# Earlier poolings, an earlier softmax for the last groups, and exponentials in place in PSUM, in a target-attention kernel on eight cores

## Chip, cores and metric

One Trainium2 chip, all 8 cores; each runs the same program on an eighth of the users and shares nothing with the others but the chip. The metric is the device time of the slowest core in microseconds. Engines: TensorE (PE), VectorE (DVE), ScalarE (ACT), GpSimd (POOL), SyncE (SP), which only issues transfers here.

## The reference

For each of 1024 users, 200 keys of 128 numbers and a mask:

```python
att_in = jnp.concatenate([qe, keys, qe - keys, qe * keys], axis=-1)   # qe: the user's query at every key
h = jax.nn.relu(att_in @ W1 + b1)          # 512 -> 256
h = jax.nn.relu(h @ W2 + b2)               # 256 -> 128
scores = (h @ W3 + b3)[..., 0]             # 128 -> 1
scores = jnp.where(mask > 0, scores, -10000.0)
probs = jax.nn.softmax(scores, axis=-1) * (mask > 0)
denom = probs.sum(axis=-1, keepdims=True)
probs = jnp.where(denom > 0, probs / jnp.maximum(denom, 1e-12), 0)
user_interest = jnp.einsum('bn,bnd->bd', probs, keys)
```

## The kernel before, in words

A core has 128 users, worked on as 64 pairs; a pair is 400 columns (200 keys of each user). All keys of the core are loaded into SBUF once. The pairs form nine groups, GROUPS = (8, 8, 8, 8, 8, 8, 8, 4, 4); a group's scores stand together in one PSUM bank, four pairs to a row step, one in each quadrant of 32 partitions.

What happens to a pair: VectorE folds the query into weights of its own for each user (`weights`, L539, two instructions). TensorE does layer 1 (L719), ScalarE evicts it with bias and relu (`hidden_layer1`, L443) and casts the high half (`high1`, L452), VectorE makes the low half (`low1`, L556). TensorE does layer 2 as six matmuls of high and low halves (L741; for the last pairs in plain float32), and ScalarE evicts it (`hidden_layer2`, L458; for the first 16 pairs VectorE does it, L565). Scores come for four pairs at once (L759).

What happens to a group: VectorE hides masked scores (`hide_masked`, L581) and finds the top (`find_top`, L587); ScalarE makes two exponentials with their sums (`exponentials`, L475), one for each user of a pair; VectorE multiplies them by the mask and sums them (`sums`, L597), bounds the denominator (`bound_sums`, L605) and inverts it (`invert`, L611). The kept exponentials lie in few partitions and have to be spread over all 128. For groups 0 to 6 SyncE does this through DRAM (`spread_by_dma`): four writes of the kept rows (L352), a wait until they have landed, then four broadcasts of two pairs each, 128x804 floats (L363). Then VectorE pools the keys, two instructions per pair (`pool_keys`, L623), and multiplies by the inverse (`normalise`, L638). Groups 7 and 8 are spread by TensorE (`spread_by_pe`, L782) into PSUM banks, and pooled from there. Of group 6, pair 48 is pooled by VectorE, and pairs 49 to 55 by GpSimd's products (L405) and ScalarE's sums (`sum_products`, L466).

What sets the order: each engine runs one loop `for t in range(STEPS)`, and constants LAG_... say how many steps behind the pair each piece of work stands. In step t VectorE makes the weights of pair t, TensorE does layer 1 of pair t-2 and layer 2 of pair t-5, ScalarE evicts pair t-2 and casts pair t-3. A group's hiding and top follow 8 steps after its last pair, exponentials and sums 9, its first pooling 13 (LAG_POOL); `POOL_STEP` gives one pair's pooling to a step. For the "hurried" groups 5 and 6 score, hiding, exponentials, sums and pooling come a step earlier. Each engine takes its instructions strictly in the order in which the loops wrote them. SyncE takes its transfers in order too: a group's writes, its broadcasts, then the mask of a later group.

Of the kernel before, what the change touches and what calls it, by code (L numbers as in the profile page):

```python
# [48 lines left out]
LAG_SCORE_HURRIED = 6  # L49
# [5 lines left out]
LAG_POOL = 13  # L55

HURRIED_LAG = {LAG_HIDE: 7, LAG_EXPS: 8, LAG_SUMS: 8, LAG_POOL: 12}
HURRIED_GROUPS = 2
# [3 lines left out]
SUMMED_BETWEEN = 2  # L62
MADE_BEFORE = 4
# [5 lines left out]
WARM_SPREAD = 9  # L69
# [22 lines left out]
def target_attention_kernel(nc, keys_t, mask, first, second, w3, b3, out):  # L92
# [17 lines left out]
    FIRST_HURRIED = FIRST_BY_PE - HURRIED_GROUPS  # L110
# [8 lines left out]
    for p in POOLED_BY_DVE:  # L119
        g = GROUP_OF[p]  # L120
        if g < FIRST_BY_PE:
            lag = HURRIED_LAG[LAG_POOL] if g >= FIRST_HURRIED else LAG_POOL
            POOL_STEP[p] = max(GROUP_LAST[g] + lag, *(step + 1 for step in POOL_STEP.values()), 0)

    SCORE_STEP = {p: p + (LAG_SCORE if GROUP_OF[p] < FIRST_HURRIED else LAG_SCORE_HURRIED)
                  for p in range(QUADRANTS - 1, N_PAIRS - 1, QUADRANTS)}
    BEFORE_SCORES = range(FIRST_PAIR_BY_PE, FIRST_PAIR_BY_PE + 2)
    AFTER_TOP = range(FIRST_PAIR_BY_PE + 2, GROUP_START[-1])


    LATE_MASKED_STEP = {FIRST_BY_PE: N_PAIRS - 1, FIRST_BY_PE + 1: N_PAIRS}
    LATE_HIDE_STEP = {FIRST_BY_PE: N_PAIRS + 2}
    LATE_SUMS_STEP = {FIRST_BY_PE: N_PAIRS + 3}
# [15 lines left out]
    with ExitStack() as ctx:  # L149
# [6 lines left out]
        def sem(name):  # L156
# [33 lines left out]
        exps = sb("exps", [P, 2, 2, N_KEYS])  # L190


# [4 lines left out]
        exp_sum = sb("exp_sum", [P, 2, 2])  # L197
# [6 lines left out]
        layer1_ps = psum("layer1_ps", [P, LAYER1_BUFS, HALVES, 512])  # L204
        layer2_ps = psum("layer2_ps", [P, LAYER2_BUFS, 512])
        score_ps = psum("score_ps", [P, SCORE_BUFS, 512])
# [40 lines left out]
        inverse_spread = sem("inverse_spread")  # L247
        normalised = sem("normalised")
        pooled_done = sem("pooled_done")
        products_done = sem("products_done")  # L250
# [3 lines left out]
        late_banks = [*(layer1_ps[:, b, h] for b in range(LAYER1_BUFS) for h in range(HALVES)),  # L254
                      *(layer2_ps[:, b] for b in range(LAYER2_BUFS)), score_ps[:, 1], score_ps[:, 0]]
        assert len(late_banks) >= N_PAIRS - FIRST_PAIR_BY_PE
# [15 lines left out]

        def groups_at(t, lag):

            return [g for g in range(FIRST_BY_PE)
                    if GROUP_LAST[g] + (HURRIED_LAG.get(lag, lag) if g >= FIRST_HURRIED else lag) == t]

# [21 lines left out]

        def wait_pooled(eng, pair):  # L300
# [10 lines left out]
        def inverses_of(g):  # L311

            if g == N_GROUPS - 1:
                return layer1_ps[:, :, :, 0:2].rearrange("p a h n -> p (a h) n")
# [12 lines left out]
        def rows_of(dram, g, q):  # L327

            first_pair = GROUP_START[g]
            return dram[first_pair:first_pair + GROUPS[g]].rearrange("(r q) n -> q r n", q=QUADRANTS)[q]  # L330

        @block.sync
        def _(sp):
# [5 lines left out]
            def load_mask(g):  # L339
                m = g % MASK_BUFS  # L340

                wait(sp, kept_done, g - MASK_BUFS + 1)
                for q in range(QUADRANTS):
                    sp.dma_start(mask_int[QUADRANT * q:QUADRANT * q + GROUPS[g] // QUADRANTS, m], rows_of(mask, g, q)
                                 ).then_inc(mask_loaded[m], 16)

            def spread_by_dma(g):
# [3 lines left out]
                for q in range(QUADRANTS):  # L351
# [4 lines left out]
                sp.wait_ge(kept_written, 16 * QUADRANTS * (g + 1))  # L356
# [42 lines left out]
        def _(pool):  # L399
# [19 lines left out]
        def _(act):  # L419
# [50 lines left out]
            def exponentials(g):  # L470

                act.wait_ge(minus_top_done, g + 1)
                wait(act, denominator_done, g - 1)
                for s in range(2):
                    nc.scalar.activation(exps[:, g % 2, s], score_ps[:, g % SCORE_BUFS, users(s)], ACT.Exp,  # L475
                                         bias=minus_top[:, g % 2, s:s + 1], accum_out=exp_sum[:, g % 2, s:s + 1]
                                         ).then_inc(exps_done, 1)

            for t in range(STEPS):
                for g in groups_at(t, LAG_EXPS):  # L480
                    exponentials(g)
                for pair in pairs_at(t, LAG_SPLIT1):
                    if pair < SPLIT_AT_ONCE and pair not in HIGH_STEP and pair in SPLIT:
                        high1(pair)
                for pair in pairs_at(t, LAG_HIDDEN1):
# [4 lines left out]
                for pair in pairs_at(t, LAG_HIDDEN2):  # L490
                    if pair in HIDDEN2_BY_ACT:
                        hidden_layer2(pair)
                for g in due(LATE_HIDE_STEP, t):
                    exponentials(g)
            for pair in BY_ACT[:SUMMED_BETWEEN]:
                sum_products(pair)
            exponentials(N_GROUPS - 1)
            for pair in BY_ACT[SUMMED_BETWEEN:]:
# [3 lines left out]
        def _(dve):  # L502
# [65 lines left out]
            def find_masked(g):  # L568

                dve.wait_ge(mask_loaded[g % MASK_BUFS], 16 * QUADRANTS * (g // MASK_BUFS + 1))  # L570
# [18 lines left out]

            def sums(g):  # L590

                if g >= 2:
                    dve.wait_ge(kept_written, 16 * QUADRANTS * (g - 1))
                for s in range(2):

                    dve.wait_ge(exps_done, 2 * g + s + 1)
                    last = nc.vector.scalar_tensor_tensor(  # L597
                        out=kept[:, g % 2, users(s)], in0=mask_int[:, g % MASK_BUFS, users(s)], scalar=0.0,
                        in1=exps[:, g % 2, s], op0=ALU.is_gt, op1=ALU.mult, accum_out=kept_sum[:, s:s + 1])
                last.then_inc(kept_done, 1)  # L600

            def bound_sums(g):

                dve.wait_ge(kept_done, g + 1)
                nc.vector.scalar_tensor_tensor(out=denominator[:], in0=exp_sum[:, g % 2], scalar=LEAST_DENOMINATOR,  # L605
# [6 lines left out]

            def pool_keys(pair):
                g = GROUP_OF[pair]
                if g < FIRST_BY_PE:
                    wait_spread(dve, pair)
                    weights_of_keys = spread_of(pair)
                else:

                    dve.wait_ge(spread_done, pair + 1 - FIRST_PAIR_BY_PE)  # L620
                    weights_of_keys = late_banks[pair - FIRST_PAIR_BY_PE][:, 0:W]
                for s in range(2):
                    last = nc.vector.scalar_tensor_tensor(  # L623
                        out=weights_of_keys[:, users(s)], in0=keys[:, pair, users(s)], scalar=1.0,
                        in1=weights_of_keys[:, users(s)], op0=ALU.mult, op1=ALU.mult,
                        accum_out=pooled[:, 2 * pair + s:2 * pair + s + 1])
# [223 lines left out]
```

## Time and profile before

| | |
|---|---|
| median of 3 runs | 197.33 us (197.31 to 197.88) |
| the profiled execution | 197.07 us |
| its span on core 7, the slowest | 195.3 us |
| spans of the cores | 191.6 to 195.3 us |
| mean granted TensorE clock | 0.985 to 0.995 |
| busy on core 7: PE, DVE, ACT, POOL | 184.7, 176.1, 170.2, 7.8 us |
| busy share: PE, DVE, ACT, POOL | 95%, 90%, 87%, 4% |
| chain that ended last | PE 82%, DMA 8%, POOL 2%, ACT 2%, issue 2%, DVE 1% |

A span is the time from a core's first instruction to its last; the 1.8 us between the execution's time and the span of core 7 lie outside what the profile shows. TensorE, VectorE and ScalarE are all busy for most of the span, so what matters is where one of them waits for another. In rows of a time line the first number is the start in us from the beginning of the span and the second the duration; instructions of an engine overlap at their ends, so a duration is somewhat longer than the distance from one start to the next.

### The profile page before, as it was taken

To read this page: it belongs to the slowest core of one execution; us is meant where nothing else is said; L and a number is where in the kernel's file an instruction comes from. 1 tells how busy PE (TensorE), PEld (TensorE's weight loads), DVE (VectorE), ACT (ScalarE), POOL (GpSimd) and SP (SyncE) were. 2 spreads that over 40 slices of the span, in tenths; PEclk is the share of its full clock that TensorE was granted. 3 is DMA by queue.
4 is the path that set the end of the run, shared out by engine and by line. 5 is a ranking of instruction groups with operands and counts; after the bars stand their busy time and mean duration, and the time that the engine had idled before them with its cause. 6 is when DMAs were issued, how large, how long until landed. Compare 5 with 4: busy or idle time off the path is not lost.

```text
span 195.3 us, 3695 instructions; the slowest of 8 cores (191.6 to 195.3 us)
## 1 busy us (share of the span) xinstructions
PE 184.7 (95%) x1077; PEld 165.9 (85%) x1077; DVE 176.1 (90%) x536; ACT 170.2 (87%) x433; POOL 7.8 (4%) x12
## 2 busy tenths in 40 slices
PE   7499999999999999999999999999999999999960
PEld 7389998989898998989898989988998989898430
DVE  0479998999989999899999999999999999988785
ACT  3159997979789899989999899989998999898575
POOL 2000000000000000000000000000000000000173
PEclk9879999999999999999999999999999999999997
DMA  6899999997370005700170028200760075002740
GB/s 134 231 284 299 333 330 343 337 328 232 69 273 4 0 6 76 264 0 5 44 291 5 7 27 201 117 3 3 88 254 3 3 138 204 0 0 30 178 149 3
DMA packets 7892, 25.86 MB, mean 132 GB/s; under 512 B 1480, under 2 KB 2240, under 8 KB 7872
## 3 DMA queue, kind: packets, MB, share of 16 engines
q1 hardware_dynamic: 7728, 25.41, 44.6%
q10 hardware_dynamic: 144, 0.20, 0.6%
q8 instruction: 9, 0.15, 0.3%
q14 instruction: 11, 0.09, 0.1%
HBM read 25.46 MB, written 0.16 MB: 131 GB/s over the span
## 4 chain that ended last, share of the span: by engine, by line
PE 82%; DMA 8%; POOL 2%; ACT 2%; issue 2%; DVE 1%; SPq 1%; POOLq 0%; ACTq 0%; DVEq 0%
PE layer_ps L719 44%; PE layer_ps L741 32%; PE score_ps L759 6%; DMA spread<-kept_dram 4%; DMA first_sb<-first 4%; POOL spread L405 2%; ACT hidden L443 1%; PE layer_ps L705 1%; DMA kept_dram<-kept 1%; POOLq L149 0%; SPq L352 0%; ACT spread L466 0%; DVE kept L597 0%; DVE spread L623 0%; ACT exps L475 0%
## 5 line engine op out<-in xcount | busy, mean ns | idle before, releaser
L443 ACT ACTIVATE hidden<-layer_ps,biases 128x200 f32<-128x200 f32 x256 | 92.5, 494 | 10.4 <-PE layer_ps L719 10.3
L719 PE MATMUL layer_ps<-keys,user_weights 128*128 128x200 f32 x512 | 99.6, 339 | 0.3 <-ACT hidden L443 0.3
L719 PEld LDWEIGHTS layer_ps<-keys,user_weights 128*128 128x128 f32 x512 | 88.7, 192 | 10.0 <-issue 6.7
L556 DVE TENSOR_TENSOR hidden_low<-hidden,hidden_high 128x800 fp32r<-128x800 f32 x62 | 61.3, 988 | 1.0 <-ACT hidden_high L452 0.8
L452 ACT CAST hidden_high<-hidden 128x800 fp32r<-128x800 f32 x61 | 57.7, 946 | 0.6
L539 DVE SCALAR_TENSOR_TENSOR user_weights<-first_sb,key_weights 128x256 f32<-128x256 f32 x128 | 56.0, 480 | 0.8 <-PE layer_ps L719 0.8
L741 PE MATMUL layer_ps<-hidden_high,w_high 128*128 128x400 f32 x124 | 51.5, 416 | 0.0
L741 PE MATMUL layer_ps<-hidden_low,w_high 128*128 128x400 f32 x124 | 42.8, 345 | 0.0
L741 PE MATMUL layer_ps<-hidden_high,w_low 128*128 128x400 f32 x124 | 42.7, 344 | 0.0
L458 ACT ACTIVATE hidden<-layer_ps,second_sb 128x400 f32<-128x400 f32 x48 | 33.5, 697 | 1.5 <-PE layer_ps L741 1.5
L623 DVE SCALAR_TENSOR_TENSOR spread<-keys,spread 128x200 f32<-128x200 f32 x98 | 31.7, 363 | 0.8 <-DMA spread<-kept_dram 0.8
L741 PEld LDWEIGHTS layer_ps<-hidden_high,w_high 128*128 128x128 f32 x124 | 23.4, 189 | 0.7 <-issue 0.7
L741 PEld LDWEIGHTS layer_ps<-hidden_high,w_low 128*128 128x128 f32 x124 | 23.4, 189 | 0.0
L741 PEld LDWEIGHTS layer_ps<-hidden_low,w_high 128*128 128x128 f32 x124 | 23.3, 188 | 0.0
L759 PE MATMUL score_ps<-hidden,w_window 128*32 128x400 f32 x128 | 14.1, 511 | 0.0
L405 POOL TENSOR_TENSOR spread<-spread,keys 128x400 f32<-128x400 f32 x7 | 6.5, 955 | 183.9 <-DVE spread L623 182.8
L565 DVE TENSOR_SCALAR hidden<-layer_ps,second_sb 128x400 f32<-128x400 f32 x16 | 10.1, 633 | 1.9 <-PE layer_ps L741 1.1
L597 DVE SCALAR_TENSOR_TENSOR kept<-mask_int,exps 128x200 f32<-128x200 int32 x18 | 6.4, 384 | 2.9 <-ACT exps L475 2.8
L623 DVE DVE_READ_ACCUMULATOR spread<-keys,spread 128x1 f32 x98 | 8.3, 84 | 0.0
L475 ACT ACTIVATE exps<-score_ps,minus_top 128x200 f32<-128x200 f32 x18 | 7.7, 444 | 0.0
L466 ACT ACTIVATE spread<-spread 128x200 f32<-128x200 f32 x14 | 5.0, 362 | 2.7 <-POOL spread L405 2.7
L759 PEld LDWEIGHTS score_ps<-hidden,w_window 128*32 128x32 f32 x128 | 2.5, 108 | 4.6 <-issue 4.6
(45 smaller groups left out, 63.6 us busy)
## 6 DMA issues: line engine op xcount, KB each, us to landing
keys<-keys_t SPq DMA_DIRECT2D x15, 800.0 KB, 17.4
spread<-kept_dram SPq DMA_DIRECT2D x28, 402.0 KB, 7.5
keys<-keys_t SPq DMA_DIRECT2D x3, 200.0 KB, 7.7
first_sb<-first SPq DMA_DIRECT2D x1, 576.0 KB, 6.9
mask_int<-mask SPq DMA_DIRECT2D x28, 3.1 KB
kept_dram<-kept SPq DMA_DIRECT2D x28, 3.1 KB
keys<-keys_t ACTq DMA_DIRECT2D x1, 200.0 KB, 7.1
second_sb<-second SPq DMA_DIRECT2D x1, 129.5 KB, 7.3
```

What stands on the lines that cost most here:

```text
L405: nc.gpsimd.tensor_tensor(spread_of(pair), spread_of(pair), keys[:, pair], ALU.mult).then_inc(products_done, 1)
L443: last = nc.scalar.activation(hidden1[:, b, h, users(s)], layer1_ps[:, ps, h, users(s)], ACT.Relu, bias=biases[:, h, user:user + 1])
L452: nc.scalar.copy(hidden1_high[:, b], hidden1[:, pair % HIDDEN1_BUFS]).then_inc(high1_by_act, 1)
L458: nc.scalar.activation(hidden2[:, pair % HIDDEN2_BUFS], layer2_ps[:, pair % LAYER2_BUFS, 0:W], ACT.Relu, bias=b2_sb[:, 0:1]).then_inc(hidd ...
L475: nc.scalar.activation(exps[:, g % 2, s], score_ps[:, g % SCORE_BUFS, users(s)], ACT.Exp, bias=minus_top[:, g % 2, s:s + 1], accum_out=exp ...
L539: last = nc.vector.scalar_tensor_tensor(out=user_weights[:, b, s], in0=w1_prod, scalar=queries[:, user:user + 1], in1=key_weights[:], op0= ...
L556: nc.vector.tensor_tensor(hidden1_low[:, b], hidden1[:, pair % HIDDEN1_BUFS], hidden1_high[:, b].bitcast(F32), ALU.subtract).then_inc(low1 ...
L565: nc.vector.tensor_scalar(hidden2[:, b], layer2_ps[:, pair % LAYER2_BUFS, 0:W], b2_sb[:, 0:1], 0.0, ALU.add, ALU.max).then_inc(hidden2_by_ ...
L623: last = nc.vector.scalar_tensor_tensor(out=weights_of_keys[:, users(s)], in0=keys[:, pair, users(s)], scalar=1.0, in1=weights_of_keys[:, ...
L719: last = nc.tensor.matmul(layer1_ps[:, ps, h, users(s)], user_weights[:, b, s, h * P:(h + 1) * P], keys[:, pair, users(s)], start=True, st ...
L741: last = nc.tensor.matmul(layer2_ps[:, ps, 0:W], w[:, h], x[:, h], start=(n == 0), stop=(n == len(parts) - 1))
L759: last = nc.tensor.matmul(score_ps[QUADRANT * q:QUADRANT * (q + 1), g % SCORE_BUFS, 0:W], w3_window[:, MOST_ROWS - 1 - row:MOST_ROWS - 1 - ...
```

## The change

- **Poolings a step earlier.** LAG_POOL goes from 13 to 12 for the groups that are not hurried.
- **Three hurried groups.** Groups 5, 6 and 7 are hurried, and by more: in the last pair's step the score goes ahead of layer 2 (`HURRIED_SCORE_STEP`), hiding and top stand 6 steps after the last pair and at the end of the step's low half, ahead of the next weights, exponentials and sums 7 steps, pooling 10 where the queue of poolings allows.
- **Exponentials in place.** `exponentials` writes over the scores in PSUM (`exp_bank`), with the sums in the two columns behind (`exp_sums`); `sums` reads PSUM. TensorE's next score into a bank waits for the denominator instead of the exponentials.
- **Row-wise transfers.** Masks are loaded and kept rows written by one transfer for each row step of four pairs (`row_step`, `row_pairs`): two for a group of eight where there were four.
- **Group 7's spread first.** `spread_last_but_one` stands ahead of the layer 2 of the last pair (`layer2_last`), which is done in two halves of 200 columns.
- **The last four pairs in two halves.** Scores (`score_last`), eviction, hiding, top (`hide_last`, `find_last_top`), exponentials and spread (`spread_last`) of group 8 are done per user half; all eight poolings of group 7 (`pool_late`) go ahead of the first hiding.
- **GpSimd's products** run seven in a row, with no stop after the fourth; ScalarE sums one pair of them ahead of the last exponentials and six behind them (two and five before). Nine warming matmuls ahead of the last spread become four.

VectorE, from group 2's reciprocal (L611, in the change L664) to the first pooling of that group; the line of the poolings is L623, in the change L667; those of group 1 stand in between, up to the normalisation (L638, in the change L696). Before:

```order
L611 RECIPROCAL kept<-denominator 128x2
L556 TENSOR_TENSOR hidden_low<-hidden,hidden_high 128x800
L539 SCALAR_TENSOR_TENSOR user_weights<-first_sb,key_weights 128x256 x2
L623 SCALAR_TENSOR_TENSOR spread,pooled<-keys,spread 128x200 x2
L556 TENSOR_TENSOR hidden_low<-hidden,hidden_high 128x800
L539 SCALAR_TENSOR_TENSOR user_weights<-first_sb,key_weights 128x256 x2
L623 SCALAR_TENSOR_TENSOR spread,pooled<-keys,spread 128x200 x2
L556 TENSOR_TENSOR hidden_low<-hidden,hidden_high 128x800
L539 SCALAR_TENSOR_TENSOR user_weights<-first_sb,key_weights 128x256 x2
L623 SCALAR_TENSOR_TENSOR spread,pooled<-keys,spread 128x200 x2
L556 TENSOR_TENSOR hidden_low<-hidden,hidden_high 128x800
L638 TENSOR_TENSOR pooled<-pooled,spread 128x16
```

and with the change:

```order
L664 RECIPROCAL kept<-denominator 128x2
L593 TENSOR_TENSOR hidden_low<-hidden,hidden_high 128x800
L576 SCALAR_TENSOR_TENSOR user_weights<-first_sb,key_weights 128x256 x2
L667 SCALAR_TENSOR_TENSOR spread,pooled<-keys,spread 128x200 x2
L593 TENSOR_TENSOR hidden_low<-hidden,hidden_high 128x800
L576 SCALAR_TENSOR_TENSOR user_weights<-first_sb,key_weights 128x256 x2
L667 SCALAR_TENSOR_TENSOR spread,pooled<-keys,spread 128x200 x2
L593 TENSOR_TENSOR hidden_low<-hidden,hidden_high 128x800
L696 TENSOR_TENSOR pooled<-pooled,spread 128x16
```

Between the reciprocal and the normalisation of group 1, behind which the group's own poolings begin, stand two pairs' poolings instead of three.

ScalarE, the end of the program: evictions of layer 2 (L458; with the change L481, and L529 for the halves of the last pair), exponentials (L475; L501) and sums of GpSimd's products (L466; L489). Before:

```order
L458 ACTIVATE hidden<-layer_ps,second_sb 128x400 x2
L475 ACTIVATE exps,exp_sum<-score_ps,minus_top 128x200 x2
L458 ACTIVATE hidden<-layer_ps,second_sb 128x400 x2
L466 ACTIVATE spread,pooled<-spread 128x200 x4
L475 ACTIVATE exps,exp_sum<-score_ps,minus_top 128x200 x2
L466 ACTIVATE spread,pooled<-spread 128x200 x10
```

and with the change:

```order
L481 ACTIVATE hidden<-banks,second_sb 128x400
L501 ACTIVATE banks<-banks,minus_top 128x200 x2
L481 ACTIVATE hidden<-banks,second_sb 128x400 x2
L529 ACTIVATE hidden<-banks,second_sb 128x200 x2
L489 ACTIVATE spread,pooled<-spread 128x200 x2
L501 ACTIVATE banks<-banks,minus_top 128x200 x2
L489 ACTIVATE spread,pooled<-spread 128x200 x12
```

Group 7's exponentials stand one eviction earlier, and twelve sums instead of ten follow the last exponentials.

The diff, cut to its core:

```diff
-LAG_POOL = 13
-HURRIED_LAG = {LAG_HIDE: 7, LAG_EXPS: 8, LAG_SUMS: 8, LAG_POOL: 12}
-HURRIED_GROUPS = 2
+LAG_POOL = 12
+LAG_SCORE_HURRIED = 6
+LAG_HIDE_HURRIED = 6
+LAG_EXPS_HURRIED = 7
+LAG_SUMS_HURRIED = 7
+LAG_POOL_HURRIED = 10
+HURRIED_GROUPS = 3
...
-SUMMED_BETWEEN = 2
-MADE_BEFORE = 4
+SUMMED_BETWEEN = 1
+EVICTED_FIRST_AT = (63, 64)
+POOLED_BEFORE_SCORES = 4
...
-WARM_SPREAD = 9
+WARM_SPREAD = 4
...
+        def exp_bank(g, s):
+            return score_ps[:, s if g == N_GROUPS - 1 else g % SCORE_BUFS]
+        def exp_sums(g):
+            return score_ps[:, :, W] if g == N_GROUPS - 1 else score_ps[:, g % SCORE_BUFS, W:ROW]
...
+        def row_step(tile, buf, r):
+            return tile[r:r + (QUADRANTS - 1) * QUADRANT + 1:QUADRANT, buf]
+        def row_pairs(dram, g, r):
+            first_pair = GROUP_START[g] + r * QUADRANTS
+            return dram[first_pair:first_pair + QUADRANTS]
...
                 sp.wait_ge(inverse_done, g + 1)
-                for q in range(QUADRANTS):
-                    sp.dma_start(rows_of(kept_dram, g, q),
-                                 kept[QUADRANT * q:QUADRANT * q + GROUPS[g] // QUADRANTS, g % 2]
-                                 ).then_inc(kept_written, 16)
+                for r in range(GROUPS[g] // QUADRANTS):
+                    sp.dma_start(row_pairs(kept_dram, g, r), row_step(kept, g % 2, r)).then_inc(kept_written, 16)
...
-            pool.wait_ge(inverse_done, FIRST_BY_PE + 1)
+            pool.wait_ge(low1_by_dve, len(SPLIT))
             wait_pooled(pool, BY_ACT[0] - 1)
-            for pair in BY_ACT[:MADE_BEFORE]:
-                products(pair)
-            pool.wait_ge(inverse_done, N_GROUPS)
-            for pair in BY_ACT[MADE_BEFORE:]:
+            for pair in BY_ACT:
                 products(pair)
...
-                    nc.scalar.activation(exps[:, g % 2, s], score_ps[:, g % SCORE_BUFS, users(s)], ACT.Exp,
-                                         bias=minus_top[:, g % 2, s:s + 1], accum_out=exp_sum[:, g % 2, s:s + 1]
-                                         ).then_inc(exps_done, 1)
+                    scores = exp_bank(g, s)[:, users(s)]
+                    nc.scalar.activation(scores, scores, ACT.Exp, bias=minus_top[:, g % 2, s:s + 1],
+                                         accum_out=exp_sums(g)[:, s:s + 1]).then_inc(exps_done, 1)
...
+            def hide_last(s):
+                g = N_GROUPS - 1
+                dve.wait_ge(scores_done, N_PAIRS // QUADRANTS + s)
...
+            def pool_late(pair, s):
+                g = GROUP_OF[pair]
+                at = pair - GROUP_START[g]
+                last_group = g == N_GROUPS - 1
+                dve.wait_ge(spread_done, GROUPS[FIRST_BY_PE] * last_group * (1 + s) + at + 1)
+                pool_user(pair, s, late_bank(at, last_group and s == 1)).then_inc(pooled_late, 1)
...
-                for g in due(LATE_HIDE_STEP, t):
+                for g in due(HURRIED_HIDE_STEP, t):
                     hide_masked(g)
                     find_top(g)
-            for pair in BEFORE_SCORES:
-                pool_keys(pair)
-            hide_masked(N_GROUPS - 1)
-            find_top(N_GROUPS - 1)
-            pool_keys(AFTER_TOP[0])
+            for pair in LAST_BUT_ONE[:POOLED_BEFORE_SCORES]:
+                for s in range(2):
+                    pool_late(pair, s)
+            hide_last(0)
+            find_last_top(0)
...
+            hide_last(1)
+            find_last_top(1)
+            normalise(FIRST_BY_PE)
...
-                    wait(pe, exps_done, 2 * (g - SCORE_BUFS + 1))
+                    wait(pe, kept_done, 2 * (g - SCORE_BUFS + 1))
+                    wait(pe, denominator_done, g - SCORE_BUFS + 1)
...
                 for pair in pairs_at(t, LAG_LAYER1):
                     layer1(pair)
+                for pair in due(HURRIED_SCORE_STEP, t):
+                    score(pair)
                 for pair in pairs_at(t, LAG_LAYER2):
-                    layer2(pair)
+                    if pair < N_PAIRS - 1:
+                        layer2(pair)
...
-            for pair in range(FIRST_PAIR_BY_PE, GROUP_START[-1]):
-                spread_by_pe(pair)
-            score(N_PAIRS - 1)
+            spread_last_but_one()
+            for s in range(2):
+                layer2_last(s)
+            for s in range(2):
+                score_last(s)
...
-            for pair in range(GROUP_START[-1], N_PAIRS):
-                spread_by_pe(pair)
-            spread_last_inverses()
+            for s in range(2):
+                spread_last(s)
```

## Rows read from the trace of the kernel before

**Rows 1.** Cores: span and mean granted TensorE clock.

```profile
core 2: 194.7 us, clock 0.985
...
core 7: 195.3 us, clock 0.985
```

**Rows 2.** Chain of waits of core 7, 60 to 110 us: start, us, what.

```profile
63.16 1.55 PE layer_ps L719 x8
...
75.51 1.10 PE layer_ps L741 x6
...
94.75 0.81 PE score_ps L759 x8
...
105.55 0.81 PE score_ps L759 x8
```

**Rows 3.** Time line of core 7, VectorE: start, us, operation, idle time before it.

```profile
64.33 0.48 DVE L539 SCALAR_TENSOR_TENSOR user_weights<-first_sb,key_weights 128x256 f32<-128x256 f32 x1
...
79.42 0.37 DVE L623 SCALAR_TENSOR_TENSOR spread<-keys,spread 128x200 f32<-128x200 f32 x1 [0.50 <-DMA spread<-kept_dram]
...
85.45 0.88 DVE L539 SCALAR_TENSOR_TENSOR user_weights<-first_sb,key_weights 128x256 f32<-128x256 f32 x2
...
91.00 0.17 DVE L611 RECIPROCAL kept<-denominator 128x2 f32<-128x2 f32 x1
...
97.32 0.36 DVE L623 SCALAR_TENSOR_TENSOR spread<-keys,spread 128x200 f32<-128x200 f32 x1
...
99.95 0.36 DVE L623 SCALAR_TENSOR_TENSOR spread<-keys,spread 128x200 f32<-128x200 f32 x1
...
105.96 0.48 DVE L539 SCALAR_TENSOR_TENSOR user_weights<-first_sb,key_weights 128x256 f32<-128x256 f32 x1
```

**Rows 4.** Time line of core 7, SyncE, group 2's writes and broadcasts.

```profile
91.20 1.35 SPq L352 DMA_DIRECT2D kept_dram<-kept  x4
93.53 2.60 SPq L363 DMA_DIRECT2D spread<-kept_dram  x4
```

**Rows 5.** Line L363, core 7, groups 1 to 4: issue to landing of four broadcasts.

```profile
DMA to landing us min/median/max: 6.1/7.7/8.7
...
DMA to landing us min/median/max: 5.8/7.4/8.3
...
DMA to landing us min/median/max: 6.3/7.6/8.4
...
DMA to landing us min/median/max: 6.8/7.9/8.7
```

**Rows 6.** Line L363, core 3, group 2.

```profile
DMA to landing us min/median/max: 4.6/6.8/7.6
```

**Rows 7.** Time line of core 7, VectorE, around group 5's top.

```profile
146.52 0.87 DVE L539 SCALAR_TENSOR_TENSOR user_weights<-first_sb,key_weights 128x256 f32<-128x256 f32 x2
...
147.98 0.57 DVE L587 TENSOR_REDUCE minus_top<-score_ps 128x2 f32<-128x400 f32 x1
```

**Rows 8.** Time line of core 7, ScalarE, the same stretch.

```profile
148.70 0.43 ACT L443 ACTIVATE hidden<-layer_ps,biases 128x200 f32<-128x200 f32 x1 [0.61 <-PE layer_ps L719]
```

**Rows 9.** Time line of core 7, TensorE, group 7's spread.

```profile
183.56 0.96 PE L782 MATMUL layer_ps<-kept,first_rows 32*128 32x402 f32 x8
```

**Rows 10.** Time line of core 7, VectorE, the tail.

```profile
184.54 0.37 DVE L623 SCALAR_TENSOR_TENSOR layer_ps<-keys,layer_ps 128x200 f32<-128x200 f32 x1
...
185.80 0.63 DVE L581 COPY_PREDICATED_SCALAR score_ps<-masked,masked_score 128x400 f32 x1
...
186.96 0.36 DVE L623 SCALAR_TENSOR_TENSOR layer_ps<-keys,layer_ps 128x200 f32<-128x200 f32 x1
...
193.24 0.17 DVE L638 TENSOR_TENSOR pooled<-pooled,spread 128x16 f32<-128x16 f32 x1
```

**Rows 11.** Time line of core 7, ScalarE, the tail.

```profile
187.48 0.41 ACT L475 ACTIVATE exps<-score_ps,minus_top 128x200 f32<-128x200 f32 x1
...
188.29 0.36 ACT L466 ACTIVATE spread<-spread 128x200 f32<-128x200 f32 x1
```

More of the change, by code:

```diff
@@ L48 @@
 LAG_SCORE = 7
-LAG_SCORE_HURRIED = 6
 LAG_MASKED = 5
@@ L484, in _ @@
                         high1(pair)
+                for g in due(HURRIED_EXPS_STEP, t):
+                    exponentials(g)
+                for pair in pairs_at(t, LAG_HIDDEN2):
+                    if pair in HIDDEN2_BY_ACT and t in EVICTED_FIRST_AT:
+                        hidden_layer2(pair)
                 for pair in pairs_at(t, LAG_HIDDEN1):
@@ L611, in invert, with pool_user @@
                 nc.vector.reciprocal(kept[:, g % 2, W:ROW], denominator[:]).then_inc(inverse_done, 1)
-            def pool_keys(pair):
-                g = GROUP_OF[pair]
[L615 to L626, printed above, removed]
-                last.then_inc(pooled_done, 1)
+            def pool_user(pair, s, weights_of_keys):
+                return nc.vector.scalar_tensor_tensor(
+                    out=weights_of_keys[:, users(s)], in0=keys[:, pair, users(s)], scalar=1.0,
+                    in1=weights_of_keys[:, users(s)], op0=ALU.mult, op1=ALU.mult,
+                    accum_out=pooled[:, 2 * pair + s:2 * pair + s + 1])
@@ L648, in _ @@
                     make_first_rows()
-                for g in groups_at(t, LAG_HIDE):
+                for g in due(HIDE_STEP, t):
                     hide_masked(g)
                     find_top(g)
+                for pair in due(POOL_STEP, t):
+                    if t in HURRIED_SUMS_STEP.values() or t >= N_PAIRS:
+                        pool_keys(pair)
+                for g in due(HURRIED_SUMS_STEP, t):
+                    sums(g)
+                    bound_sums(g)
+                    invert(g)
                 for pair in due(HIGH_STEP, t):
@@ L684, in _ @@
             invert(N_GROUPS - 1)
-            for pair in AFTER_TOP[1:]:
-                pool_keys(pair)
-            normalise(FIRST_BY_PE)
-            for pair in range(GROUP_START[-1], N_PAIRS):
-                pool_keys(pair)
+            for s in range(2):
+                for pair in range(GROUP_START[-1], N_PAIRS):
+                    pool_late(pair, s)
             normalise(N_GROUPS - 1)
@@ L786, in spread_last_inverses, with layer2_last @@
[L786 to L794 removed]
+            def layer2_last(s):
+                pair = N_PAIRS - 1
+                wait_hidden2(pe, pair - LAYER2_BUFS + s)
+                for h in range(HALVES):
+                    last = nc.tensor.matmul(layer2_ps[:, 1 - s, users(s)], w2_sb[:, h],
+                                            hidden1[:, pair % HIDDEN1_BUFS, h, users(s)],
+                                            start=(h == 0), stop=(h == HALVES - 1))
+                last.then_inc(layer2_done, 1)
@@ new lines, in score_last @@
+            def score_last(s):
+                pe.wait_ge(hidden2_by_act, len(HIDDEN2_BY_ACT) + s)
+                if s == 1:
+                    pe.wait_ge(inverse_done, FIRST_BY_PE + 1)
+                for q in range(QUADRANTS):
+                    last = nc.tensor.matmul(score_ps[QUADRANT * q:QUADRANT * (q + 1), s, users(s)],
+                                            w3_window[:, MOST_ROWS - 1:MOST_ROWS - 1 + QUADRANT],
+                                            hidden2[:, (GROUP_START[-1] + q) % HIDDEN2_BUFS, users(s)],
+                                            start=True, stop=True)
+                last.then_inc(scores_done, 1)
@@ new lines, in spread_last_but_one @@
+            def spread_last_but_one():
+                pe.wait_ge(inverse_done, FIRST_BY_PE + 1)
+                pe.wait_ge(first_rows_ready, QUADRANTS)
+                pe.wait_ge(hidden1_done, N_PAIRS)
+                for q in range(QUADRANTS):
+                    rows = slice(QUADRANT * q, QUADRANT * (q + 1))
+                    nc.tensor.matmul(late_bank(q, False)[:, 0:ROW], first_rows[rows, :], kept[rows, FIRST_BY_PE % 2],
+                                     start=True, stop=True).then_inc(spread_done, 1)
@@ new lines, in spread_last @@
+            def spread_last(s):
+                if s == 0:
+                    pe.wait_ge(kept_done, 2 * N_GROUPS - 1)
+                    pe.wait_ge(normalised, FIRST_BY_PE)
+                else:
+                    pe.wait_ge(inverse_done, N_GROUPS)
+                columns = slice(0, N_KEYS) if s == 0 else slice(N_KEYS, ROW)
+                for q in range(QUADRANTS):
+                    rows = slice(QUADRANT * q, QUADRANT * (q + 1))
+                    last = nc.tensor.matmul(late_bank(q, s == 1)[:, columns], first_rows[rows, :],
+                                            kept[rows, (N_GROUPS - 1) % 2, columns], start=True, stop=True
+                                            ).then_inc(spread_done, 1)
```

164 lines of the change are left out of this document (83 added, 81 removed).

## The prediction, written before the changed kernel ran

> **What bounds the kernel now.** I read first the cores, then the chain of waits of the slowest one, then VectorE's and SyncE's time lines, then the landings of the broadcasts, and last the tail. Core 7 ends last at 195.3 us, core 2 follows at 194.7 [rows 1]; the profiled execution took 197.07 us, 1.8 us more than core 7's span and 0.26 us below the median of the runs, 197.33 us. My sum is made against 197.07. About 0.3%, 0.6 us, is what a measurement of this kernel can tell from no change.
>
> The chain of core 7 shows TensorE with no gap in the body: the scores of four pairs stand at 94.75 and again at 105.55 [rows 2], so four pairs take 10.80 us and a group of eight 21.6 us. TensorE sets the pace of the body. But VectorE runs close behind: its weights of one step start at 85.45, and those of the step eight later at 105.96 [rows 3]. That is 20.5 us per group with hardly a wait, so VectorE gains only 1.1 us per group on TensorE. At step 23 its weights start at 64.33 where TensorE's layer 1 of that step starts at 63.16 [rows 2, 3]: it is 1.2 us behind. A wait on VectorE of over 1.1 us per group is therefore not recovered within the group.
>
> One such wait is already there. The first pooling of group 1 at 79.42 stood idle for 0.50 us until the broadcast from DRAM had landed [rows 3]. The time from a group's reciprocal to its first pooling is just enough in this kernel; the change takes a step out of it.
>
> **The body: pooling one step earlier (groups 1 to 4).** In group 2 the reciprocal starts at 91.00, and the pooling that now comes first stands at 99.95, 8.95 us later. In the change the first pooling takes the place of the one at 97.32, that is 6.32 us after the reciprocal [rows 3] (three steps instead of four). In that time SyncE has to do the following:
> - 0.20 us from the reciprocal at 91.00 to the first write of the kept rows at 91.20 [rows 4].
> - The writes, and their landing, until the first broadcast is issued at 93.53: 2.33 us. Four issues take 1.35 us of it [rows 4]. The change issues two, which saves half, 0.68 us: 1.65 us are left.
> - The landing of the first of four broadcasts of a group: 6.1, 5.8, 6.3 and 6.8 us in groups 1 to 4 of core 7 [rows 5].
>
> The wait of a group is the landing + 0.20 + 1.65 − 6.32, so the landing − 4.47: 1.6, 1.3, 1.8 and 2.3 us, together 7.1 us (from unrounded terms). A delay of VectorE does not shorten it, since reciprocal and pooling shift together. For group 0 I count nothing, as VectorE still evicts layer 2 between its reciprocal and its poolings. The rows bound the price of one group from both sides: on core 3 the same landing in group 2 was 4.6 us [rows 6], which makes 0.1 us of wait, and 6.8 us is the top of the four [rows 5], which makes 2.3. I take core 7's own values, because the slowest core sets the time and nothing in the change touches the broadcasts.
>
> The Trainium skill ("SBUF — State Buffer", section "The DMA setup-cost knee") gives a transfer about 2 us and its bytes at 436 GB/s. By that an estimate for the 0.41 MB of one broadcast is 2.9 us, and no group would wait. The rows show twice that, with four broadcasts issued within 1.4 us of each other.
>
> **From the wait to TensorE.** VectorE's lag where the hurried group 5 needs its top (step 54, 31 steps after step 23) is 1.2 + 0.6 + 7.1 − 31/8 × 1.1 (4.3) = 4.6 us. The 0.6 is one pair's pooling more that has been done by any step (two instructions of 0.36 us [rows 3] that overlap at their ends). The lag itself up to then is no stall: weights and low halves are made two steps (5.4 us) ahead of their use, and an ordinary group's exponentials come a whole step after its top.
>
> At the hurried group 5 that margin is gone. The change puts hide and top ahead of the weights that start at 146.52. Before, the top started at 147.98 and took 0.57 [rows 7]; without the weights (0.87) in front it would end at 147.7. ScalarE comes to the exponentials at once after that, and its next piece of work starts at 148.70 after 0.61 us idle [rows 8]. So some 0.7 us of the lag goes unnoticed, and 3.9 us stop ScalarE. Behind the exponentials in its order stand the evictions of layer 1 and the casts, for which TensorE waits: TensorE slips by about 3.9 us. The two buffers of layer 1 can swallow up to 2 us of that if ScalarE catches up later; I take none of it, since TensorE then waits for those evictions at the pairs that follow, and keep it for the range. Groups 5 and 6 add no wait: their poolings stay queued behind those of the group before, five steps after their reciprocal.
>
> **The tail.** The score of group 7 goes ahead of one layer 2, which takes 1.10 us [rows 2]; what follows it, up to the spread of group 7, comes 1.1 us earlier. That spread starts at 183.56 [rows 9], and the last normalisation at 193.24 [rows 10], 9.7 us later. In the change, counted from the spread: the first late pooling after 0.98 (184.54); eight of them instead of four, at 1.26 us per four (184.54 to 185.80), make 3.5; hide and top took 1.16 us at full width (185.80 to 186.96) [rows 10], and two halves lie between that (if cost goes by columns) and twice it (if it goes by instructions). By columns, the nearer guess for 200 or 400 columns, it is 4.7. The last pair of exponentials takes 0.8 us together (187.48 to 188.29), so the second half 0.4 and some 0.2 of hand-over: 5.3. Then ScalarE has 12 sums at 0.36 [rows 11], 4.3 us: 9.6, with the last normalisation right behind. VectorE's eight last poolings end before that. So the tail from the spread keeps its length and the 1.1 us ahead of it is the gain: −1.0 us. On core 2, which ends 0.6 earlier, I allow half.
>
> The in-place exponentials, sums read from PSUM, mask loads in two rows and nine warming matmuls made four are nothing: the first two keep their widths on engines that take 0.3 to 0.4 us per 200 columns from PSUM as from SBUF ([rows 10] against [rows 3]), the loads come long before use, and the warming stands in a wait. GpSimd's seven products without a stop come early enough for ScalarE's order; if not, the tail's cover is gone, as in the third rival.
>
> Sum: 197.07 + 3.9 − 1.0 = **200.0 us**. This case's own range is 197.9 (2 us swallowed by the buffers) to 201.6 (1.0 more from longer writes, 0.6 less slack on ScalarE).
>
> **Rivals.**
> 1. *The broadcasts land in time* (faster, the other side). If the first landing is no longer than core 3's 4.6 us [rows 6] on all cores, the wait is 0.1 us per group, and VectorE's 1.1 us takes it. It decides below about 5.5 us (wait below 1.1). Then only the tail is left: 197.07 − 1.0 = 196.1 us (core 7 ends its span at 194.3, core 2 at 194.2). For it: core 3's row. The rule of the Trainium skill named above is this rival's rule. Against it: four landings of 5.8 to 6.8 us [rows 5] and the idle 0.50 at 79.42 [rows 3], with a whole step more to spare.
> 2. *Waits half as long.* With landings some 0.7 us shorter, since VectorE's delays move this core's broadcasts away from those of other cores, the wait is 0.6 to 1.6 us, 4.3 in all; the lag at group 5 is 1.8 and the slip 1.1, which the tail's 1.0 pays back: 197.2, within 0.6 of no change.
> 3. *The tail doesn't shorten.* Halves at full price add 1.16 us and take the gain away; with rival 1's landings the time is then 196.1 + 1.2 = 197.3 us: no change.
>
> **How the numbers follow.** The forecast has 0.58, since four landings and an idle row stand for it on the core that sets the time; rival 1 has 0.29, since one execution's landings need not be those of others, and cores with 4.6 us exist; rivals 2 and 3 have 0.13 together. Faster is rival 1, 0.29; same 0.13; slower 0.58. The range goes from 196.0, which holds most of rival 1, to 201.6.
>
> **What would show it.** Right: VectorE idle on broadcasts ahead of the first poolings of groups 1 to 4 by 1 to 2.5 us each on the slowest core; ScalarE idle for some microseconds ahead of group 5's exponentials, released by VectorE; a gap of TensorE right behind. In the tail, the spread of group 7 ahead of the last layer 2, and sums on ScalarE as the last work. Wrong: landings under 5.5 us in groups 1 to 4, no gap of TensorE between the head and the last layer 2, and a span about 1 us shorter.

## The result, and the profile after

The changed kernel takes 198.72 us (median of 6 runs, 198.32 to 199.26), the kernel before 197.56 us beside it: a ratio of 1.0059 with a 95% interval of 1.0042 to 1.0077, so 1.2 us slower. The forecast was 200.0 us. Its sign is there, and so are the waits on the broadcasts that it named; they are shorter, their way to TensorE is in part another, and the size is less than half.

The profiled execution took 198.32 us. Spans by core:

```profile
core 0: 193.1 us, clock 0.995
core 1: 196.4 us, clock 0.993
core 2: 192.5 us, clock 0.994
core 3: 196.1 us, clock 0.993
core 4: 191.2 us, clock 0.994
core 5: 196.1 us, clock 0.984
core 6: 192.7 us, clock 0.994
core 7: 196.4 us, clock 0.980
```

The cores fall into two kinds: of each pair of neighbours one takes 196 us and the other 191 to 193, and so it is in all six runs (each pair has exactly one of over 195 us). Something of the forecast and of its first rival happened side by side, and the long cores set the time. I follow core 7, which ends with core 1. VectorE's idle time ahead of the first poolings of groups 0 to 4 (L667), in its time line:

```profile
56.28 0.37 DVE L667 SCALAR_TENSOR_TENSOR spread<-keys,spread 128x200 f32<-128x200 f32 x1 [0.85 <-DMA spread<-kept_dram]
79.17 0.37 DVE L667 SCALAR_TENSOR_TENSOR spread<-keys,spread 128x200 f32<-128x200 f32 x1 [1.74 <-DMA spread<-kept_dram]
100.43 0.37 DVE L667 SCALAR_TENSOR_TENSOR spread<-keys,spread 128x200 f32<-128x200 f32 x1 [0.66 <-DMA spread<-kept_dram]
121.69 0.37 DVE L667 SCALAR_TENSOR_TENSOR spread<-keys,spread 128x200 f32<-128x200 f32 x1 [0.67 <-DMA spread<-kept_dram]
143.18 0.37 DVE L667 SCALAR_TENSOR_TENSOR spread<-keys,spread 128x200 f32<-128x200 f32 x1 [0.90 <-DMA spread<-kept_dram]
```

That is 4.8 us in all, over half of it in groups 0 and 1. SyncE's time line around group 2 answers to [rows 4], and the landings of the broadcasts of groups 0 to 4 (line L390) to [rows 5]:

```profile
93.48 1.04 SPq L381 DMA_DIRECT2D kept_dram<-kept  x2
95.65 1.74 SPq L390 DMA_DIRECT2D spread<-kept_dram  x4
```

```profile
DMA to landing us min/median/max: 6.0/7.9/8.9
...
DMA to landing us min/median/max: 5.6/7.0/7.6
...
DMA to landing us min/median/max: 4.8/6.0/6.8
...
DMA to landing us min/median/max: 4.6/5.9/6.7
...
DMA to landing us min/median/max: 5.0/6.0/6.8
```

From the first write to the first broadcast now go 2.17 us where 2.33 went before: two transfers of four rows take 0.52 us each to issue, four of two rows took 0.34. So 0.16 us is saved, not 0.68. The first landing is 6.0 and 5.6 us in groups 0 and 1, but only 4.6 to 5.0 from group 2 on.

Where the wait reaches TensorE, the chain of waits of core 7 shows:

```profile
50.28 5.98 DMA spread<-kept_dram
...
73.50 5.64 DMA spread<-kept_dram
...
79.83 0.92 DVE hidden_low L593
80.75 0.04 issue
80.79 1.36 PE banks L810 x6
...
95.78 0.81 PE banks L829 x8
...
106.58 0.81 PE banks L829 x8
...
168.00 0.49 ACT hidden L481
...
168.54 0.88 PE banks L829 x8
...
184.44 0.99 PE banks L865 x8
```

From group 0's broadcast up to 80.75 the chain runs over transfers and VectorE, not over TensorE as in [rows 2]; TensorE then starts layer 2 at once when the low half is there. It is not the only time. In the time line of TensorE's weight loads (PEld), layer 2 (L810) waits for VectorE's low half (L593) at three more places:

```profile
60.99 0.19 PEld L810 LDWEIGHTS banks<-hidden_high,w_high 128*128 128x128 f32 x1 [0.31 <-DVE hidden_low L593]
...
72.07 0.19 PEld L810 LDWEIGHTS banks<-hidden_high,w_high 128*128 128x128 f32 x1 [0.28 <-DVE hidden_low L593]
...
94.41 0.19 PEld L810 LDWEIGHTS banks<-hidden_high,w_high 128*128 128x128 f32 x1 [0.28 <-DVE hidden_low L593]
```

The scores that stood at 94.75 and 105.55 [rows 2] stand at 95.78 and 106.58: 1.03 us lost by then, with the old pace of 10.80 us between them. ScalarE waits for the top at the exponentials of groups 1 and 2 too, for 0.85 and 0.83 us, but no wait of TensorE in this stretch is put down to ScalarE. A second loss ends at 168.54, where TensorE waits for ScalarE. Its cause stands earlier, in ScalarE's time line at the exponentials (L501) of group 5:

```profile
150.75 0.40 ACT L501 ACTIVATE banks<-banks,minus_top 128x200 f32<-128x200 f32 x1 [1.03 <-DVE minus_top L624]
```

Of the four long cores only core 7 shows this second loss. At group 5 ScalarE waits 0.28 us on core 1, 0.17 us on core 3 and not at all on core 5, and on these three TensorE keeps its old pace from group 3 to the last pair. Core 1 ends with core 7 because its TensorE ran 0.9 us behind core 7's already at 30 us, ahead of all these waits.

Layer 1 of the last pair, in TensorE's time line before and with the change:

```profile
176.09 1.51 PE L719 MATMUL layer_ps<-keys,user_weights 128*128 128x200 f32 x8
```

```profile
177.90 1.52 PE L788 MATMUL banks<-keys,user_weights 128*128 128x200 f32 x8
```

So 1.81 us are lost up to there. Group 7's spread, at 184.44, is 0.88 later than in [rows 9]: the score ahead of layer 2 gave back 0.93. The tail, in the time lines of VectorE and ScalarE (L489 are the sums):

```profile
185.41 0.37 DVE L667 SCALAR_TENSOR_TENSOR banks<-keys,banks 128x200 f32<-128x200 f32 x1 [0.39 <-PE banks L865]
...
187.97 0.43 DVE L632 COPY_PREDICATED_SCALAR banks<-masked,masked_score 128x200 f32 x1
...
189.44 0.15 DVE L696 TENSOR_TENSOR pooled<-pooled,banks 128x8 f32<-128x8 f32 x1
...
194.37 0.18 DVE L696 TENSOR_TENSOR pooled<-pooled,spread 128x16 f32<-128x16 f32 x1 [0.76 <-ACT spread L489]
```

```profile
188.83 0.40 ACT L501 ACTIVATE banks<-banks,minus_top 128x200 f32<-128x200 f32 x1 [0.72 <-DVE minus_top L640]
...
193.81 0.36 ACT L489 ACTIVATE spread<-spread 128x200 f32<-128x200 f32 x1
```

ScalarE's sums end last, as forecast. From spread to last normalisation go 9.93 us (9.68 before). The account for core 7 is thus +1.81 in the body, −0.93 from the score, +0.25 in the tail: +1.13 us, of the 1.25 by which the profiled executions differ.

### The profile page after: what moved, and what is told of

Read it like the earlier page. It is cut to its first block, busy times and chain, and to the rows that moved or that the text cites. A ratio compares the mean times of both kernels' runs of the same rounds, so it can differ in the third digit from the quotient of the medians.

```text
span 196.4 us, 3677 instructions; the slowest of 8 cores (191.2 to 196.4 us)
## 1 busy us (share of the span) xinstructions
PE 185.7 (95%) x1084; PEld 166.4 (85%) x1084; DVE 174.9 (89%) x538; ACT 169.9 (87%) x434; POOL 7.7 (4%) x12
## 4 chain that ended last, share of the span: by engine, by line
PE 72%; DMA 11%; DVE 11%; ACT 3%; issue 2%; SPq 1%; ACTq 0%; DVEq 0%
PE banks L788 37%; PE banks L810 28%; DMA spread<-kept_dram 6%; PE banks L829 5%; DMA first_sb<-first 3%; DVE hidden_low L593 3%; ACT spread L489 2%; DMA kept_dram<-kept 2%; DVE spread L667 2%; DVE user_weights L576 2%; DVE banks L667 1%; PE banks L774 1%; DVE kept L650 1%; ACT banks L501 1%; DVE hidden L602 1%
## 5 line engine op out<-in xcount | busy, mean ns | idle before, releaser
L466 ACT ACTIVATE hidden<-banks,biases 128x200 f32<-128x200 f32 x256 | 93.3, 511 | 8.5 <-PE banks L788 8.3
L788 PE MATMUL banks<-keys,user_weights 128*128 128x200 f32 x512 | 99.9, 339 | 0.0
L788 PEld LDWEIGHTS banks<-keys,user_weights 128*128 128x128 f32 x512 | 89.1, 193 | 8.5 <-issue 5.1
L593 DVE TENSOR_TENSOR hidden_low<-hidden,hidden_high 128x800 fp32r<-128x800 f32 x62 | 61.2, 987 | 0.3 <-ACT hidden_high L475 0.2
L475 ACT CAST hidden_high<-hidden 128x800 fp32r<-128x800 f32 x61 | 58.3, 955 | 0.6
L810 PE MATMUL banks<-hidden_high,w_high 128*128 128x400 f32 x124 | 51.1, 412 | 0.3 <-DVE hidden_low L593 0.3
L810 PE MATMUL banks<-hidden_low,w_high 128*128 128x400 f32 x124 | 42.8, 345 | 0.0
L810 PE MATMUL banks<-hidden_high,w_low 128*128 128x400 f32 x124 | 42.7, 344 | 0.0
L667 DVE SCALAR_TENSOR_TENSOR spread<-keys,spread 128x200 f32<-128x200 f32 x98 | 31.8, 362 | 4.1 <-DMA spread<-kept_dram 4.1
L481 ACT ACTIVATE hidden<-banks,second_sb 128x400 f32<-128x400 f32 x47 | 33.5, 712 | 1.6 <-PE banks L810 1.4
L810 PEld LDWEIGHTS banks<-hidden_high,w_high 128*128 128x128 f32 x124 | 23.4, 189 | 3.3 <-DVE hidden_low L593 2.5
L810 PEld LDWEIGHTS banks<-hidden_high,w_low 128*128 128x128 f32 x124 | 23.5, 189 | 0.0
L810 PEld LDWEIGHTS banks<-hidden_low,w_high 128*128 128x128 f32 x124 | 23.3, 188 | 0.0
L501 ACT ACTIVATE banks<-banks,minus_top 128x200 f32<-128x200 f32 x18 | 7.1, 409 | 3.3 <-DVE minus_top L624 2.3
L667 DVE DVE_READ_ACCUMULATOR spread<-keys,spread 128x1 f32 x98 | 8.2, 83 | 0.0
```

Of the source, the lines that this page charges most:

```text
L466: last = nc.scalar.activation(hidden1[:, b, h, users(s)], layer1_ps[:, ps, h, users(s)], ACT.Relu, bias=biases[:, h, user:user + 1])
L475: nc.scalar.copy(hidden1_high[:, b], hidden1[:, pair % HIDDEN1_BUFS]).then_inc(high1_by_act, 1)
L481: nc.scalar.activation(hidden2[:, pair % HIDDEN2_BUFS], layer2_ps[:, pair % LAYER2_BUFS, 0:W], ACT.Relu, bias=b2_sb[:, 0:1]).then_inc(hidd ...
L501: nc.scalar.activation(scores, scores, ACT.Exp, bias=minus_top[:, g % 2, s:s + 1], accum_out=exp_sums(g)[:, s:s + 1]).then_inc(exps_done, 1)
L593: nc.vector.tensor_tensor(hidden1_low[:, b], hidden1[:, pair % HIDDEN1_BUFS], hidden1_high[:, b].bitcast(F32), ALU.subtract).then_inc(low1 ...
L667: return nc.vector.scalar_tensor_tensor(out=weights_of_keys[:, users(s)], in0=keys[:, pair, users(s)], scalar=1.0, in1=weights_of_keys[:, ...
```

## The experiments

Runs e1 to e8 met a slower chip, where the kernel before took 200.6 us beside each of them (197.3 beside e9), so ratios to it are compared.

| run | what | ratio | 95% interval |
|---|---|---|---|
| e5 | the change | 1.0089 | 1.0049 to 1.0129 |
| e1 | the change, pooling at 13 | 0.9960 | 0.9930 to 0.9989 |
| e4 | the same order as e1 | 0.9975 | 0.9945 to 1.0006 |
| e6 | 12 for groups 0 and 1, 13 from group 2 | 1.0038 | 1.0004 to 1.0073 |
| e2 | before, pooling at 12 | 1.0105 | 1.0067 to 1.0143 |
| e3 | before, row-wise transfers | 1.0031 | 0.9999 to 1.0063 |
| e8 | e1, score behind layer 2 | 1.0014 | 0.9978 to 1.0051 |
| e7 | e1, two pairs' sums ahead | 0.9935 | 0.9901 to 0.9968 |
| e9 | e1, 2.45 us of idle work on VectorE | 0.9993 | 0.9972 to 1.0015 |

**e1: pooling back at 13 steps, and e5: the change again.**

```diff
-LAG_POOL = 12
+LAG_POOL = 13
```

> The change with the poolings of groups 0 to 4 back at 13 steps, all else as changed. Theory (the loss is the wait of the first poolings for the broadcasts): no first pooling of groups 1 to 4 waits over 0.3 us, TensorE slips by under 0.3 us in the body, and only the gain of group 7's earlier score is left: 0.7 to 1.0 us under the kernel before. Rival (the hurried groups' earlier top stops ScalarE by itself): the time stays within 0.4 us of the change, about 1 us over the kernel before.

> The change itself, on the chip of the runs beside it, so that they can be compared with it and not with the kernel before alone. Expected: 0.6% (1.2 us) over the kernel before, as first measured; first poolings idle on the broadcasts for 4 to 5 us in all on the slowest cores, of which groups 0 and 1 over half, and landings of the first broadcast at 5 to 6 us in groups 0 and 1, under 5.2 us in groups 2 to 4.

With 13 the loss of 0.9% turns into a gain of 0.4%, 0.8 us of 200.6, and the intervals lie apart. No first pooling waits, but for at most 0.8 us in group 1 of two cores. The rival falls: with the hurried groups as changed, ScalarE no longer waits at group 5. In e5 the slowest core waited 5.8 us on broadcasts in four groups, and 1.41 at group 5's exponentials. Its group 2 landed in 5.9 us, longer than expected.

**e4, meant as 13 for groups 0 and 1 alone.**

> The change with 13 steps for groups 0 and 1 alone, 12 for groups 2 to 4. If the 1.3 us that TensorE lost before group 3 came from the waits of groups 0 and 1 (0.9 and 1.7 us), those are gone and the rest is 0.7 to 0.9 us at the hurried group 5: 0.2 to 0.6 us under the kernel before. If groups 2 to 4 now wait as long as groups 0 and 1 did (no delay before them has spread the cores' broadcasts), the slip is 1.5 us or more and the time is at least 0.3 us over the kernel before.

The edit adds 1 to the lag of groups 0 and 1. As a step takes one pooling only, the later groups queue behind them, and the order on every engine comes out as in e1. It is a second measurement of e1, and tells nothing of its own question.

**e6: which groups' waits count.**

```diff
-    LAG_POOL_HURRIED if g in HURRIED else LAG_POOL
+    LAG_POOL_HURRIED if g in HURRIED else LAG_POOL + (2 <= g < 5)
```

> The change with 12 steps for groups 0 and 1 and 13 from group 2 on. If the 1.3 us that TensorE lost before group 3 comes from the waits of groups 0 and 1, it stays, and the rest, which TensorE lost at the hurried group 5, goes: between the kernel before and 0.6 us over it. If the waits of groups 2 to 4 are what counts (the prediction's place, the hurried group 5), the loss goes whole: 0.7 to 1.0 us under the kernel before, as with 13 steps for all.

Between all at 13 and all at 12 lie 1.29%. The waits of groups 0 and 1 alone make 0.78% of it (1.6 us), the rest 0.51% (1.0 us). The intervals are wide: e6's lies apart from e1's, but overlaps e5's, so the second share is not shown. The shares are near those of the 1.3 and 0.8 us in core 7's account. In this run ScalarE doesn't wait at group 5. Core 3's VectorE waits once:

```profile
82.59 0.37 DVE L667 SCALAR_TENSOR_TENSOR spread<-keys,spread 128x200 f32<-128x200 f32 x1 [2.34 <-DMA spread<-kept_dram]
```

**e2 and e3: one part on the kernel before.** e2 sets LAG_POOL to 12; e3 takes over `row_step` and `row_pairs`.

> The kernel before with the poolings of the ordinary groups at 12 steps, nothing else changed. Theory: four writes instead of two make the waits 0.7 us longer per group than in the change, about 8 us over groups 0 to 4; without the earlier score to pay back, 3 to 4 us over the kernel before. Rival (the pooling step does not matter): within 0.3 us of the kernel before.

> The kernel before with masks loaded and kept rows written by row steps, two transfers where there were four. Theory as predicted: writes to first broadcast 0.7 us shorter, landings unchanged at 5.8 to 6.8 us in groups 1 to 4 of the slowest core, the 0.5 us wait of group 1 gone, time within 0.3 us of the kernel before. Rival (the fewer transfers also shorten the landing, which is why groups 2 to 4 of the change landed in 4.6 to 5.0): landings of groups 2 to 4 at 4.6 to 5.2 us here too.

e2 is 2.1 us slower, without any of the change's other parts: the step of the pooling does it alone. The 3 to 4 us expected were too many, as in the prediction, since here too the landings fall (core 6, the slowest but one, groups 1 to 3):

```profile
DMA to landing us min/median/max: 6.6/7.9/8.6
DMA to landing us min/median/max: 4.7/5.9/6.6
DMA to landing us min/median/max: 4.6/5.8/6.2
```

e3 changes nothing that can be measured, and its landings stay at 5.5 to 6.9 us on core 7, so the row-wise writes are not what shortens them. The wait of group 1 was not gone there: it was 0.9 us, with a landing of 6.9.

**e8: the score behind layer 2 again.**

```diff
-                for pair in due(HURRIED_SCORE_STEP, t):
-                    score(pair)
                 for pair in pairs_at(t, LAG_LAYER2):
...
-                for pair in due(SCORE_STEP, t):
+                for pair in due(HURRIED_SCORE_STEP, t) + due(SCORE_STEP, t):
```

> The change with 13 steps and with the hurried groups' scores behind layer 2 of their step, as before. Theory (the tail's gain is the layer 2 that no longer stands in front of group 7's score): 1.1 us is lost again at the end, so 0.1 to 0.4 us over the kernel before. Rival (the gain comes from the spread ahead of the last layer 2 and the halves): within 0.3 us of 13 steps alone.

It stands 0.5% (1.1 us) over e1: the theory's size, though the two intervals overlap. On its slowest core (6) the chain of waits runs over TensorE alone from 60 to 182 us, so what is lost is lost at the end.

**e7: two pairs' sums ahead of the last exponentials.**

```diff
-SUMMED_BETWEEN = 1
+SUMMED_BETWEEN = 2
```

> The change with 13 steps and with two pairs' sums ahead of the last exponentials instead of one. ScalarE sat idle for 0.7 to 0.9 us ahead of these exponentials, as long as two more sums take, and its sums end last; so ten sums are left behind and the end comes 0.7 us earlier: 1.4 to 1.7 us under the kernel before. Rival (the products come too late, or VectorE's last poolings then end last): no better than 13 steps alone, 0.5 to 1.0 us under the kernel before.

1.3 us under the kernel before, a little less than expected; against e1 alone the 0.5 us are within the intervals. The tail of core 0 shows the idle time before the exponentials filled, and VectorE's last pooling and ScalarE's last sum ending together:

```profile
190.96 0.40 ACT L501 ACTIVATE banks<-banks,minus_top 128x200 f32<-128x200 f32 x1 [0.24 <-DVE minus_top L640]
...
195.24 0.36 ACT L489 ACTIVATE spread<-spread 128x200 f32<-128x200 f32 x1
```

```profile
195.09 0.41 DVE L667 SCALAR_TENSOR_TENSOR banks<-keys,banks 128x200 f32<-128x200 f32 x1
...
195.79 0.18 DVE L696 TENSOR_TENSOR pooled<-pooled,spread 128x16 f32<-128x16 f32 x1
```

This version is faster than both kernels.

**e9: a fixed delay in place of the waits.**

```diff
+                for n in {20: (0,), 28: (1, 2)}.get(t, ()):
+                    nc.vector.tensor_tensor(delay[:, n], first 660 columns of two pairs' keys, ALU.add)
```

> The change with 13 steps, and with additions of 660 columns into a tile that nothing reads put into VectorE's order: one ahead of step 20's other work, two ahead of step 28's, about 2.2 us, near the 2.6 us that groups 0 and 1 of the change made VectorE wait. It asks why the landings of groups 2 to 4 were short (3.6 to 5.0 us) in the change. If it is enough that all cores run some 2 us later, they are as short here on the cores whose group 0 took over 5 us. If it needs waits that differ from core to core, they stay at 4.6 to 6.5 us, as with 13 steps. As to time: VectorE has 2.2 us more to do and lags by them, but no margin at the hurried group is used up by waits, so 0 to 1.2 us over 13 steps alone, within 0.8 us of the kernel before.

The additions took 0.84 and 1.61 us. Core 7's landings of groups 2 to 4 stayed long:

```profile
DMA to landing us min/median/max: 6.4/8.0/8.8
DMA to landing us min/median/max: 6.3/7.6/8.6
DMA to landing us min/median/max: 6.2/8.2/9.2
```

So on this core a delay that is the same on all cores doesn't shorten them. The cores don't answer alike: on cores 1 and 4, whose group 0 took over 5 us as well, groups 2 to 4 landed in 4.7 to 5.4 us. The time is that of the kernel before, 0.3% over e1's ratio, and ScalarE waits at the exponentials of groups 1 and 2 but not at group 5's.

## Why the prediction was right and wrong

- **The place was half right.** The first poolings wait for the broadcasts on the long cores, and e1, e2 and e6 show that the pooling step makes the loss. The way through group 5's top and ScalarE to TensorE was taken on core 7, but not on the other three long cores.
- **The step that failed is the sum of the waits:** "1.6, 1.3, 1.8 and 2.3 us, together 7.1 us". Measured were 1.74, 0.66, 0.67 and 0.90, together 4.0, and 0.85 in group 0, for which I counted nothing. Group 1, the first that was costed, came out as computed by luck, as two errors cancelled: the writes saved less (2.36 us are left there, not 1.65) and the landing was 5.6, not 6.1. In groups 2 to 4 the landings were 4.6 to 5.0 us instead of 5.8 to 6.8. I had taken them as fixed, from an execution in which no core waited much; with waits in front, they shorten. That was the mechanism of rival 2, whose waits of 4.3 us are nearly what came; the price lies between the forecast's and rival 2's.
- **The second step that failed is the margin of the low halves.** "The lag itself up to then is no stall" missed: on core 7 1.3 us of the slip came before group 3's scores, through the low halves themselves. The program makes them two steps ahead, but at the end of a step and on an engine that runs behind, and I took VectorE's lag at step 23, the quietest of a group. In the kernel before, the low half of the very next step ended 0.8 us before its layer 2 began, and not 5.4 (time lines of core 7, VectorE and TensorE):

```profile
69.97 0.99 DVE L556 TENSOR_TENSOR hidden_low<-hidden,hidden_high 128x800 fp32r<-128x800 f32 x1
```

```profile
71.75 0.48 PE L741 MATMUL layer_ps<-hidden_high,w_high 128*128 128x400 f32 x1
```

- **At the hurried group 5** ScalarE waited 1.03 us and not 3.9; TensorE lost 0.8 there. The slack of 0.7 us does not follow from its rows either: from 147.7 to 148.09, where ScalarE fell idle, are 0.4.
- **The slip:** +3.9 us forecast; 2.1 measured (1.3 + 0.8, with a start 0.25 earlier, so 1.81 on the clock of the span). With the 4.8 us of waits that were measured, the prediction's own sum gives 1.6 us: the waits taken too long and the margin taken too wide partly cancelled, which was luck.
- **The tail:** −1.0 us forecast, −0.68 measured. The score ahead of layer 2 gave 0.93 and not 1.1, and the tail from the spread grew by 0.25. Eight poolings took 2.56 us from 185.41 (2.5 forecast). Hiding and top in halves took 1.47 us (187.97 to 189.44), between the 1.16 by columns that I took and twice that.
- **Rival 1** is near what the short cores show: landings of 3.4 to 4.3 us, with one wait of 0.4 to 1.0 us on each. The Trainium skill's rule beside it ("SBUF — State Buffer", "The DMA setup-cost knee") fits even these poorly: the shortest first landing in the profile of the change is 3.4 us, against an estimate of 2.9.
- **Why the landings shorten.** Not by the row-wise writes (e3), nor by the delay as such (e9). What they follow in all profiles is how long after its neighbour a core starts to broadcast; cores 0 and 1, 2 and 3, 4 and 5, 6 and 7 are neighbours. Core 6 started group 2's broadcasts at these times, before and with the change:

```profile
92.33 1.76 SPq L363 DMA_DIRECT2D spread<-kept_dram  x4
```

```profile
91.72 1.75 SPq L390 DMA_DIRECT2D spread<-kept_dram  x4
```

  Core 7 was 1.2 us behind it before [rows 4] and 3.9 with the change. Its waits had moved it away from its neighbour, which fits the shorter landings of groups 2 to 4. In e6 core 3 waited 2.34 us once, but stayed 1.4 to 1.5 us behind core 2 and kept landings of 5.6 to 6.2; in e9 core 7 stayed within 0.1 us of core 6. No run sets this distance alone, and what two neighbours share is open.

## What to carry to other kernels

A landing time read from a trace belongs to the order it was read in: when the consumer starts to wait, the landing can move, here with the distance to the neighbouring core's transfers, so a forecast needs the sum with shorter landings as a case of its own and not as an unlikely one. Lag between engines, and the margin that it uses up, are to be read from rows at the worst step within a period, not at a quiet one and not in steps of the program. Moving a consumer earlier than its transfer lands gains nothing and costs an engine with 5% of slack its place; here one step back, and one constant in the tail, turn 0.9% of loss into 0.65% of gain.

## What the runs showed of the hardware that was not expected

The first landing of a group's broadcasts follows what the neighbouring core does. Over the eleven profiles, four pairs of neighbours and groups 0 to 6, the core that starts less than 2 us after its neighbour sees its first broadcast land in 4.9 to 7.0 us (mean 6.0), the one that starts 3 us or more after it in 3.5 to 5.6 us (mean 4.6). The later core's landing and the distance correlate by −0.86; for any other way to pair the cores the figure lies between −0.1 and 0.2. Starts are counted from each core's own span start.

Two transfers of four rows saved hardly anything over four of two rows, as each took 0.52 us to issue instead of 0.34. And one `sums` instruction of the kernel before took twice the time of the others, beside GpSimd's products; in the change, with the exponentials in PSUM, it doesn't, though the products run beside it too (185.16 to 191.6):

```profile
188.08 0.70 DVE L597 SCALAR_TENSOR_TENSOR kept<-mask_int,exps 128x200 f32<-128x200 int32 x1 [0.39 <-ACT exps L475]
```

```profile
189.51 0.36 DVE L650 SCALAR_TENSOR_TENSOR kept<-mask_int,banks 128x200 f32<-128x200 int32 x1
```

This agrees with the Trainium skill ("SBUF — State Buffer", "SBUF: two separate sides"), by which a VectorE instruction with two inputs in SBUF and a GpSimd one that reads SBUF lock each other out of a shared port pair.
